# Cross-attention with routed experts: weight loads in narrower pieces, v ahead of q/k, splits off GpSimd, rank product and q/k half moved

## The chip, the cores and the metric

The kernel runs on one core of a Trainium2 chip. The metric is the device time of one execution in microseconds (us). Three runs of the kernel before took 587.17 to 587.60 us, with a median of 587.33.

## The reference, cut to what matters

Eight sequences x of 256 rows by 256 columns attend to a context of the same shape, with 16 heads of 64. Then each row goes through one of four experts, chosen by a router.

```python
xn  = layernorm(layernorm(x)) * gamma + beta          # (8, 256, 256)
q   = xn @ w_q                                        # 256 -> 1024, 16 heads of 64
k,v = split(ctx @ w_kv)                               # 256 -> 2 x 1024
p   = softmax(q * 64**-0.5 @ k.T)
x   = x + (p @ v @ w_out + b_out) * tanh(gate)
xf  = layernorm(x)
e   = argmax(xf @ Wr + br)                            # one of 4 experts per row
x   = x + relu(xf @ We1[e] + be1[e]) @ We2[e] + be2[e]
```

## The kernel before, in words

Products that need more precision than one pass gives are made of three (`three`, L1082): an operand is split into a high part (written by ScalarE) and a low part (the rest, by VectorE or GpSimd), and high by high, high by low and low by high are summed in a PSUM bank.

**Stages.** An opening loads and splits the weights and makes the operands of the first sequence. The attention part then runs over eight batches (sequences, `b`) of four groups (`gq`), numbered through as `n` from 0 to 31; a group is four heads, that is two head pairs. The groups of a batch are called first to fourth here. An end phase sorts the rows by expert and runs 19 tiles of rows through the experts.

**A group.** For group n VectorE finds the row maxima of four heads (`maxima`, L773), ScalarE takes the exponentials with the row sums (`exponentials`, L576), VectorE takes reciprocals (`inverse_sums`, L779), GpSimd multiplies (`normalise`, L470). TensorE meanwhile follows its written order (`body`, L1202): first q/k product of group n+1 (`project_qk`), a side job, transposes of heads 0 and 1 (`transpose_p`), second q/k product, side jobs, transposes of heads 2 and 3, scores of group n+1, and `attend` (p times v) of group n. ScalarE copies the transposed p out (`evacuate_pt`) and makes the high part of q/k (`qk_high`), VectorE the low part (`qk_low`). The side jobs: in the first group of a batch the first half of the output product (`out0`), the transposes of the next context (`pc`) and the rank product of two batches before (`rk0`); in the second group `out1` and the transposes of the next x (`px`); in the third and fourth the v products (`v1a`, `v1b`, `v0a`, `v0b`), the transposes for the router and the router itself.

**What sets the order.** Each engine works through its own program in order; semaphores tie them. The q/k products and all side jobs share two PSUM banks (`m_ps`, banks 6 and 7). The lists PRE, FIRST, SECOND, JOBS and LAST (L233 to L241) number them as jobs; a job takes bank `jb % 2`, and each job waits until the job two before it has been read out (`m_free`, counted in order). So the place of a job in the list decides both its bank and what it waits for.

```python
def bank_of(jb):
    return m_ps[jb % 2]
# project_qk, project_v, transposes, project_out:
wait(pe, m_free, jb - 1)
```

**The opening.** SP issues all loads in order: x of batch 0, its context, then the weights by column halves (`load_half`, L332): columns 0 to 511 of w_q and of the k part, gamma and beta, the other halves, all of v, w_out, small constants, the rest of x, the next context. The weights lie in chunks of 512 columns (CQ, CK, CV, CO). ScalarE makes the high parts in the order of SPLIT (L270 to L272); VectorE the low parts of q and k (L716), GpSimd those of v and, in the groups of batch 0, of w_out (L479). VectorE normalises x of batch 0 (`norm_a`, `norm_b`), TensorE transposes it, VectorE applies gamma and beta (`x_affine`, L733) and makes the low parts. TensorE then makes both q/k products of group 0 and its scores, waits for the low parts of v (L1198) and makes two v products.

**GpSimd** also scales the output bias by tanh(gate) (`b_out_gated`, L464), adds it to x (`add_b_out`, L456, third group) and takes the root for the normalisation (`twice_rstd`, L444, first group).

## Time and profile before

| | us |
|---|---|
| median of three runs | 587.33 |
| profiled execution | 587.47 |
| its span in the trace | 585.7 |
| TensorE matmuls busy | 526.2 (90%) |
| VectorE, ScalarE, GpSimd busy | 360.2, 302.0, 221.0 |
| mean granted TensorE clock | 0.97 of full |

The span is what the trace shows between the first and the last instruction; the execution's own time is 1.77 us longer. PE is TensorE, DVE VectorE, ACT ScalarE, POOL GpSimd, SP the engine that issues loads. In a timeline a row gives the start, the duration, the engine, the source line and the operation, with the idle time before it and what ended it in brackets; "x4" means that many instructions merged, and the duration then spans them all. The granted clock is a share of 2.4 GHz; 0.50 is 1.2 GHz.

### The profile page before, as it was taken

How to read it: one execution, taken by the hardware profiler on the slowest of the kernel's cores; microseconds unless marked ns; L12 is line 12 of the kernel's file. 1: busy time of each engine (PE TensorE's matmuls, PEld its weight loads, DVE VectorE, ACT ScalarE, POOL GpSimd, SP SyncE). 2: the span in 40 equal slices, each digit the busy share in tenths (PEclk: the TensorE clock that was granted, in tenths of full speed). 3: DMA queues.
4: the chain of work that ended last, by engine and by line, in shares of the span. 5: the costliest groups of instructions: out<-in, count | busy, mean ns of one | idle time of the engine just before them, and what ended most of it. 6: DMA issues, size and time to landing. Idle time of an engine off the chain costs nothing.

```text
span 585.7 us, 11678 instructions
## 1 busy us (share of the span) xinstructions
PE 526.2 (90%) x4202; PEld 457.0 (78%) x4202; DVE 360.2 (61%) x869; ACT 302.0 (52%) x859; POOL 221.0 (38%) x268
## 2 busy tenths in 40 slices
PE   1698999999999999999999999999725999999995
PEld 1587888889788888878878887887624889999995
DVE  4266566665765675676576567557688555555552
ACT  3477667556666656665665676566851112211121
POOL 1465345332454443355344345424321123222232
PEclk9899999999999999999999999999956899999999
DMA  8600025000000000000000000102971011111100
GB/s 284 191 20 1 2 89 218 1 2 19 1 20 19 1 11 28 2 1 19 20 1 20 1 1 2 46 2 67 365 198 38 19 37 38 40 37 43 41 20 15
DMA packets 19750, 29.00 MB, mean 50 GB/s; under 512 B 2287, under 2 KB 15984, under 8 KB 19568
## 3 DMA queue, kind: packets, MB, share of 16 engines
q1 hardware_dynamic: 12672, 14.09, 8.0%
q10 hardware_dynamic: 5344, 9.96, 4.7%
q0 software_dynamic: 1680, 4.22, 2.0%
q8 instruction: 35, 0.57, 0.4%
q14 instruction: 19, 0.16, 0.1%
HBM read 22.06 MB, written 6.60 MB: 49 GB/s over the span
## 4 chain that ended last, share of the span: by engine, by line
PE 73%; ACT 11%; DVE 10%; DMA 2%; issue 2%; POOL 1%; SPq 0%; POOLq 0%; DVEq 0%; ACTq 0%
PE bank L1086 17%; PE bank L1088 15%; PE bank L1087 15%; PE bank L1139 7%; ACT p_sb L579 7%; PE bank L1152 7%; PE bank L1125 6%; DVE qk_lo_sb L770 3%; PE bank L1304 3%; ACT qk_hi_sb L574 2%; DVE w_lo L938 1%; PE bank L1175 1%; PE bank L1113 1%; DVE neg_max L775 1%; DMA w_lo<-in_w_q 1%
## 5 line engine op out<-in xcount | busy, mean ns | idle before, releaser
L474 POOL TENSOR_TENSOR p_sb<-p_sb,inv_sum 128x512 f32<-128x512 f32 x128 | 130.7, 1042 | 159.4 <-DVE inv_sum L781 159.3
L579 ACT ACTIVATE p_sb<-bank,neg_max 128x256 f32<-128x256 f32 x256 | 117.9, 479 | 37.1 <-DVE neg_max L775 37.1
L587 ACT ACTIVATE pt_sb<-bank 128x512 f32<-128x512 f32 x128 | 70.1, 604 | 72.7 <-PE bank L1139 72.5
L775 DVE TENSOR_REDUCE neg_max<-bank 128x2 f32<-128x512 f32 x128 | 81.3, 679 | 20.3 <-PE bank L1125 20.3
L770 DVE TENSOR_TENSOR qk_lo_sb<-bank,qk_hi_sb 128x512 fp32r<-128x512 f32 x64 | 44.3, 692 | 59.8 <-ACT qk_hi_sb L574 59.8
L677 ACT ACTIVATE h1t_hi<-bank 128x512 fp32r<-128x512 f32 x38 | 20.7, 596 | 104.1 <-PE bank L1304 104.1
L1139 PE MATMUL bank<-ident,p_sb 128*128 128x128 f32 x512 | 67.3, 274 | 1.3 <-DVE o_lo L788 0.5
L1152 PE MATMUL bank<-pt_sb,v_sb 128*64 128x256 f32 x512 | 62.3, 385 | 0.0
L1139 PEld LDWEIGHTS bank<-ident,p_sb 128*128 128x128 f32 x512 | 58.5, 142 | 4.4 <-POOL p_sb L474 1.4
L574 ACT ACTIVATE qk_hi_sb<-bank 128x512 fp32r<-128x512 f32 x64 | 39.1, 611 | 35.3 <-PE bank L1088 35.3
L579 ACT ACTIVATION_READ_ACCUMULATOR p_sb<-bank,neg_max 128x1 f32 x256 | 54.0, 211 | 0.0
L544 POOL DMA_INDIRECT out_x<-y_sb,idx x19 | 19.1, 1004 | 89.1 <-DVE y_sb L1045 84.8
L1086 PE MATMUL bank<-xt_hi,w_hi 128*128 128x256 f32 x128 | 42.9, 335 | 10.6 <-DVE qk_lo_sb L770 5.4
L1152 PEld LDWEIGHTS bank<-pt_sb,v_sb 128*64 128x64 f32 x512 | 33.9, 136 | 18.0
L1086 PEld LDWEIGHTS bank<-xt_hi,w_hi 128*128 128x128 f32 x128 | 24.8, 194 | 25.2 <-issue 17.1
L1086 PE MATMUL bank<-w_hi,h1t_hi 128*128 x152 | 42.8, 281 | 1.1 <-DVE h1t_lo L1029 1.1
L1087 PE MATMUL bank<-w_lo,h1t_hi 128*128 x152 | 42.6, 280 | 0.0
L1088 PE MATMUL bank<-w_hi,h1t_lo 128*128 x152 | 42.5, 280 | 0.0
L1125 PE MATMUL bank<-qk_hi_sb 64*128 64x256 f32 x256 | 39.6, 305 | 0.5 <-DVE qk_lo_sb L770 0.5
L781 DVE RECIPROCAL inv_sum<-row_sum 128x2 f32<-128x2 f32 x128 | 20.6, 162 | 29.6 <-ACT p_sb L579 25.2
L1086 PE MATMUL bank<-wo_hi,o_hi 128*128 128x256 f32 x128 | 36.8, 288 | 0.0
L1087 PE MATMUL bank<-xt_lo,w_hi 128*128 128x256 f32 x128 | 36.7, 287 | 0.0
(145 smaller groups left out, 1386.7 us busy)
## 6 DMA issues: line engine op xcount, KB each, us to landing
w_lo<-in_we ACTq DMA_DIRECT2D x4, 1024.0 KB, 8.5
w_lo<-in_we ACTq DMA_DIRECT2D x1, 4096.0 KB, 23.8
xg<-expert_rows SPq DMA_DIRECT2D x19, 129.5 KB, 2.1
c_in<-in_ctx SPq DMA_DIRECT2D x8, 256.0 KB, 2.6
expert_rows<-xn SPq DMA_DIRECT2D x5, 388.5 KB, 8.3
x_all<-in_x SPq DMA_DIRECT2D x1, 1792.0 KB, 11.3
x_all<-in_be ACTq DMA_DIRECT2D x1, 1536.0 KB, 7.9
w_lo<-in_w_q SPq DMA_DIRECT2D x2, 512.0 KB, 6.6
```

Of the source, the lines that this page charges most:

```text
L474: g.tensor_tensor(pv, pv, rs, ALU.mult).then_inc(norm_done, 1)
L574: a.activation(qk_pair(qk_hi_sb, 2 * (n % 2) + k), bank_of(jb)[:, :], ACT.Copy).then_inc(qk_hi, 1)
L579: last = a.activation(p_sb[:, (h * TB + t) * S:(h * TB + t + 1) * S], s_ps[h][:, t * S:(t + 1) * S], ACT.Exp, bias=neg_max[:, h * TB + t:h ...
L587: a.activation(pt_sb[:, h * TB * S:(h + 1) * TB * S], t_ps[h % 2][:, :], ACT.Copy).then_inc(pt_done, 1)
L770: v.tensor_tensor(qk_pair(qk_lo_sb, slot), bank_of(qk_job(n, k))[:, :], qk_pair(qk_hi_sb, slot).bitcast(F32), ALU.subtract).then_inc(m_fre ...
L775: v.tensor_reduce(neg_max[:, h * TB:(h + 1) * TB], s_ps[h][:, :].rearrange("p (t k) -> p t k", t=TB), AX.X, ALU.max, negate=True).then_inc ...
L1086: mm(outp, lh, rh, start=first and k == 0, stop=False)
L1087: mm(outp, lh, rl, start=False, stop=False)
L1088: last = mm(outp, ll, rh, start=False, stop=final and k == n - 1)
L1125: last = mm(s_ps[2 * k + j][:, t * S:(t + 1) * S], q_of(qw, slot, j, t), k_of(kw, slot, j), start=(i == 0), stop=(i == 2))
L1139: last = nc.tensor.transpose(t_ps[h % 2][:, kt * S + t * P:kt * S + (t + 1) * P], p_sb[:, c:c + P], ident[:, :])
L1152: last = mm(o_ps[half(j), k * S:(k + 1) * S], v_sb[:, c:c + DH], pt_sb[:, ((2 * k + j) * TB + kt) * S:((2 * k + j) * TB + kt + 1) * S], st ...
```

## The change

The loads: the context of batch 0 goes ahead of x; then columns 0 to 511 of v, columns 0 to 255 of w_q and of k, gamma and beta, columns 256 to 511 of w_q and k, the other half of v, the other halves of w_q and k; the rest as before. The splits follow in pieces of those widths. All low parts of weights are VectorE's: GpSimd makes none. In the opening the context is transposed first, the first v product comes ahead of the first q/k product, and gamma and beta of batch 0 are applied on ScalarE by two ACTIVATE instructions with the function Identity. In each group `qk_high(n+1, 0)` goes ahead of the exponentials of the fourth head, and `qk_low(n+1, 0)` ahead of its reciprocal. The high part of a w_out chunk in batch 0 goes behind two copies of p, its low part to VectorE behind the second `qk_low`. The rank product follows `out0` directly, and its copy on VectorE follows the residual. `add_b_out` goes from the third to the first group, and `b_out_gated` behind the first group's products. In the diff below, `raw_piece` and the new `chunk` address the columns a to z of a chunk, `split_before(part)` is the number of pieces in SPLIT up to the end of a part, and `split_hi` and `split_lo` do for such a piece what they did for a chunk.

```diff
...
-        PRE = ("px", "pc", "qa", "qb", "v0a", "v0b")
+        PRE = ("pc", "px", "v0a", "qa", "qb", "v0b")
         FIRST = ("qa0", "qb0", "pc", "qa1", "qb1", "px", "qa2", "v1a", "qb2", "v1b", "qa3", "v0a", "qb3", "v0b")
...
                   "qa3", "v0a", "qb3", "v0b", "lg")
-        JOBS = ("qa0", "out0", "qb0", "pc", "rk0", "qa1", "out1", "qb1", "px", "qa2", "v1a", "qb2", "v1b", "tf",
+        JOBS = ("qa0", "out0", "rk0", "qb0", "pc", "qa1", "out1", "qb1", "px", "qa2", "v1a", "qb2", "v1b", "tf",
                 "qa3", "v0a", "qb3", "v0b", "lg")
-        LAST = ("qa0", "out0", "qb0", "rk0", "qa1", "out1", "qb1", "qa2", "v1a", "qb2", "v1b", "tf", "lg")
+        LAST = ("qa0", "out0", "rk0", "qb0", "qa1", "out1", "qb1", "qa2", "v1a", "qb2", "v1b", "tf", "lg")
         AFTER = ("out0", "out1", "tf", "lg", "rk")
...
             return w[:, hp * D:(hp + 1) * D]
-        SPLIT_FIRST = (CQ, CQ + 2, CK, CK + 2)
-        SPLIT_THEN = (CQ + 1, CQ + 3, CK + 1, CK + 3)
-        SPLIT = SPLIT_FIRST + SPLIT_THEN + tuple(range(CV, WCH))
-        def chunk(w, wo, c):
-            return w[:, c * CH:(c + 1) * CH] if c < CO else wo[:, (c - CO) * CH:(c - CO + 1) * CH]
+        V_FIRST = tuple((c, 0, CH) for c in (CV, CV + 2))
+        QK_A = tuple((c, 0, CH // 2) for c in (CQ, CQ + 2, CK, CK + 2))
+        QK_B = tuple((c, CH // 2, CH) for c in (CQ, CQ + 2, CK, CK + 2))
+        V_REST = tuple((c, 0, CH) for c in (CV + 1, CV + 3))
+        QK_C = tuple((c, 0, CH) for c in (CQ + 1, CQ + 3, CK + 1, CK + 3))
+        OUT = tuple((c, 0, CH) for c in range(CO, WCH))
+        SPLIT = V_FIRST + QK_A + QK_B + V_REST + QK_C + OUT
...
         def _(sp):
+            sp.dma_start(c_in[:, :].rearrange("p (t d) -> p t d", d=D),
+                         ctx[0].rearrange("(t p) d -> p t d", p=P)).then_inc(c_sem, 16)
             sp.dma_start(x_all[:, 0:TB * D].rearrange("p (t d) -> p t d", d=D),
                          x[0].rearrange("(t p) d -> p t d", p=P)).then_inc(x_in, 16)
-            sp.dma_start(c_in[:, :].rearrange("p (t d) -> p t d", d=D),
-                         ctx[0].rearrange("(t p) d -> p t d", p=P)).then_inc(c_sem, 16)
             raw = w1_raw
-            def load_half(first_chunk, src, k, arrived):
-                cols = raw[:, first_chunk * CH:(first_chunk + 4) * CH].rearrange("p (c k n) -> p c k n", c=DC, k=2)
-                sp.dma_start(cols[:, :, k, :], src.rearrange("(c p) (k n) -> k p c n", p=P, k=2)[k]).then_inc(arrived, 16)
-            load_half(CQ, w_q, 0, wq_in)
-            load_half(CK, w_kv[:, 0:INNER], 0, wk_in)
+            def load_columns(first_chunk, src, a, z, arrived):
+                cols = raw[:, first_chunk * CH:(first_chunk + 4) * CH].rearrange("p (c n) -> p c n", c=DC)
+                sp.dma_start(cols[:, :, a:z], src[:, a:z].rearrange("(c p) n -> p c n", p=P)).then_inc(arrived, 16)
+            w_k, w_v = w_kv[:, 0:INNER], w_kv[:, INNER:]
+            load_columns(CV, w_v, 0, CH, wv_in)
+            load_columns(CQ, w_q, 0, CH // 2, wq_in)
+            load_columns(CK, w_k, 0, CH // 2, wq_in)
             sp.dma_start(gamma_c[:, :], gamma).then_inc(consts_in, 16)
             sp.dma_start(beta_c[:, :], beta).then_inc(consts_in, 16)
...
+            load_columns(CQ, w_q, CH // 2, CH, wk_in)
+            load_columns(CK, w_k, CH // 2, CH, wk_in)
+            load_columns(CV, w_v, CH, INNER, wv_rest_in)
+            load_columns(CQ, w_q, CH, INNER, wqk_rest_in)
+            load_columns(CK, w_k, CH, INNER, wqk_rest_in)
             sp.dma_start(raw[:, CO * CH:WCH * CH].rearrange("p (c n) -> p c n", c=HP),
...
             twice_rstd(1)
-            def split_lo(c):
-                pool.wait_ge(whi_done, SPLIT.index(c) + 1)
-                g.tensor_tensor(chunk(w_lo, wo_lo, c), w1_raw[:, c * CH:(c + 1) * CH],
-                                chunk(w_hi, wo_hi, c).bitcast(F32), ALU.subtract).then_inc(vo_lo_done, 1)
-            for c in range(CV, CO):
-                split_lo(c)
-            b_out_gated()
             def body(b, gq, p, n, first, last):
...
                     normalise(n, h)
-                if first:
-                    split_lo(CO + gq)
+                if n == 0:
+                    b_out_gated()
                 if gq == 0:
+                    add_b_out(b)
                     if not last:
...
                     rstd_step(mv3, var_e3, rstd3, var3_done, b, rstd3_done)
-                if gq == 2:
-                    add_b_out(b)
                 if gq == 3 and b >= 2:
...
             a = nc.scalar
...
+            def first_x_affine():
+                act.wait_ge(consts_in, 32)
+                act.wait_ge(m_done, job(-1, "px") + 1)
+                for c in range(DC):
+                    last = a.activation(xt_f[:, c * S:(c + 1) * S], bank_of(job(-1, "px"))[:, c * S:(c + 1) * S],
+                                        ACT.Identity, scale=gamma_c[:, c:c + 1], bias=beta_c[:, c:c + 1])
+                last.then_inc(m_free, 1)
             def ctx_hi(jb, par):
...
                 a.activation(o_hi[:, c:c + 2 * S], o_ps[:, :], ACT.Copy).then_inc(oh_done, 1)
-            for c in SPLIT_FIRST:
-                split_hi(c, {CQ: wq_in, CK: wk_in}.get(c))
+            act.wait_ge(wv_in, 16)
+            for piece in V_FIRST:
+                split_hi(piece)
+            ctx_hi(job(-1, "pc"), 0)
+            act.wait_ge(wq_in, 32)
+            for piece in QK_A:
+                split_hi(piece)
+            act.wait_ge(m_free, job(-1, "pc") + 1)
+            first_x_affine()
             x_hi(job(-1, "px"), 0)
-            ctx_hi(job(-1, "pc"), 0)
+            act.wait_ge(wk_in, 32)
+            for piece in QK_B:
+                split_hi(piece)
+            act.wait_ge(wv_rest_in, 16)
+            for piece in V_REST:
+                split_hi(piece)
+            qk_high(0, 0)
             act.wait_ge(wqk_rest_in, 32)
-            for c in SPLIT_THEN[:2]:
-                split_hi(c, None)
-            qk_high(0, 0)
+            for piece in QK_C[:2]:
+                split_hi(piece)
             qk_high(0, 1)
-            for c in SPLIT_THEN[2:]:
-                split_hi(c, None)
-            for c in range(CV, CO):
-                split_hi(c, {CV: wv_in}.get(c))
-            act.wait_ge(gate_in, 64)
-            a.activation(tanh_c[:, :], gate_c[:, :], ACT.Tanh).then_inc(tanh_done, 1)
+            for piece in QK_C[2:]:
+                split_hi(piece)
             def body(b, gq, p, n, first, last):
...
                 exponentials(n, 2)
-                exponentials(n, 3)
-                if first:
-                    split_hi(CO + gq, wo_in if gq == 0 else None)
                 if n + 1 < NQ:
                     qk_high(n + 1, 0)
+                exponentials(n, 3)
+                if n == 0:
+                    act.wait_ge(gate_in, 64)
+                    a.activation(tanh_c[:, :], gate_c[:, :], ACT.Tanh).then_inc(tanh_done, 1)
+                    act.wait_ge(wo_in, 16)
                 evacuate_pt(n, 0)
                 evacuate_pt(n, 1)
+                if first:
+                    split_hi(OUT[gq])
                 if n + 1 < NQ:
...
             norm_a(0)
+            for piece in V_FIRST:
+                split_lo(piece)
             norm_b(0)
-            split_lo(SPLIT_FIRST[0])
-            split_lo(SPLIT_FIRST[1])
-            split_lo(SPLIT_FIRST[2])
-            dve.wait_ge(consts_in, 32)
-            x_affine(0, job(-1, "px"))
-            split_lo(SPLIT_FIRST[3])
+            ctx_low(0, job(-1, "pc"), 0)
+            for piece in QK_A:
+                split_lo(piece)
             x_low(0, 0)
-            ctx_low(0, job(-1, "pc"), 0)
-            for c in SPLIT_THEN[:2]:
-                split_lo(c)
+            v_evacuate(job(-1, "v0a"), 0, 0)
+            for piece in QK_B + V_REST:
+                split_lo(piece)
             qk_low(0, 0)
+            for piece in QK_C[:2]:
+                split_lo(piece)
             qk_low(0, 1)
-            for c in SPLIT_THEN[2:]:
-                split_lo(c)
+            for piece in QK_C[2:]:
+                split_lo(piece)
             maxima(0, 0)
             maxima(0, 1)
-            v_evacuate(job(-1, "v0a"), 0, 0)
+            v_evacuate(job(-1, "v0b"), 0, 1)
             maxima(0, 2)
...
             maxima(0, 3)
-            v_evacuate(job(-1, "v0b"), 0, 1)
             inverse_sums(0, 1)
...
                 inverse_sums(n, 2)
-                inverse_sums(n, 3)
                 if n + 1 < NQ:
                     qk_low(n + 1, 0)
+                inverse_sums(n, 3)
                 if gq < 2 and not first:
                     residual(b - 1, gq, job(b, f"out{gq}"))
+                if gq == 0 and b >= 2:
+                    ranks(job(b, "rk0"))
                 if gq == 2:
...
                     qk_low(n + 1, 1)
+                if first:
+                    split_lo(OUT[gq])
                 if gq == 0 and not last:
                     ctx_low(b + 1, job(b, "pc"), 1 - p)
-                if gq == 0 and b >= 2:
-                    ranks(job(b, "rk0"))
                 if gq == 1 and not last:
...
             pe.wait_ge(consts_set, 2)
+            pe.wait_ge(c_sem, 16)
+            transposes(job(-1, "pc"), c_in[:, :])
             pe.wait_ge(xn_done, 1)
             transposes(job(-1, "px"), xn[:, :])
-            pe.wait_ge(c_sem, 16)
-            transposes(job(-1, "pc"), c_in[:, :])
-            pe.wait_ge(wlo_done, len(SPLIT_FIRST))
+            pe.wait_ge(wlo_done, split_before(V_FIRST))
+            pe.wait_ge(m_free, job(-1, "pc") + 1)
+            project_v(job(-1, "v0a"), 0, 0, 0)
+            pe.wait_ge(wlo_done, split_before(QK_A))
             pe.wait_ge(xt_done, 1)
-            pe.wait_ge(m_free, 2)
             project_qk(0, 0)
...
             scores(0, 1)
-            pe.wait_ge(vo_lo_done, CO - CV)
-            project_v(job(-1, "v0a"), 0, 0, 0)
             project_v(job(-1, "v0b"), 0, 1, 0)
...
                 more = n + 1 < NQ
+                if n == 0:
+                    pe.wait_ge(wlo_done, split_before(QK_B))
                 if n == 1:
-                    pe.wait_ge(wlo_done, CV)
+                    pe.wait_ge(wlo_done, split_before(QK_C))
                     pe.wait_ge(gate_in, 64)
...
                     if b == 1:
-                        pe.wait_ge(vo_lo_done, WCH - CV)
+                        pe.wait_ge(wlo_done, split_before(OUT))
                     project_out(job(b, "out0"), 0, 1 - p)
+                if gq == 0 and b >= 2:
+                    pe.wait_ge(m_free, job(b, "rk0") - 1)
+                    rank(b - 2, bank_of(job(b, "rk0"))).then_inc(m_done, 1)
                 if gq == 1 and not first:
...
                     transposes(job(b, "pc"), c_in[:, :])
-                if gq == 0 and b >= 2:
-                    pe.wait_ge(m_free, job(b, "rk0") - 1)
-                    rank(b - 2, bank_of(job(b, "rk0"))).then_inc(m_done, 1)
                 if gq == 1 and not last:
...
```

## Rows read from the trace of the kernel before

**Rows 1.** The page, part 1: busy us (share of the span) and instructions of each engine

```profile
PE 526.2 (90%) x4202; PEld 457.0 (78%) x4202; DVE 360.2 (61%) x869; ACT 302.0 (52%) x859; POOL 221.0 (38%) x268
```

**Rows 2.** Waits of TensorE's matmuls from 60 to 440 us: total, times, longest

```profile
PE bank L1086 <- DVE qk_lo_sb L770: 5.0, 8, 0.7
...
PE bank L1182 <- DVE qk_lo_sb L770: 4.9, 5, 1.0
```

**Rows 3.** The chain that ended last, 0 to 14 us: start, us, what

```profile
1.84 6.47 DMA w_lo<-in_w_q
```

**Rows 4.** Timeline of the opening: start, us, engine, line; in brackets the idle time before

```profile
6.08 0.74 DVE L712 TENSOR_SCALAR xn<-x_all,mv,rstd 128x256 f32<-128x256 f32 x2 [1.22 <-POOL rstd L448]
...
8.34 2.42 ACT L559 ACTIVATE w_hi<-w_lo 128x512 fp32r<-128x512 f32 x4 [6.22 <-DMA w_lo<-in_w_q]
...
12.56 0.69 DVE L744 TENSOR_TENSOR xt_lo<-xt_f,xt_hi 128x512 fp32r<-128x512 f32 x1
...
13.34 0.47 SPq L352 DMA_DIRECT2D x_all<-in_x  x1
...
14.89 0.41 PE L1086 MATMUL bank<-xt_hi,w_hi 128*128 128x256 f32 x1
...
18.45 0.28 PE L1088 MATMUL bank<-ct_hi,w_lo 128*128 128x256 f32 x1
...
21.35 5.09 POOL L482 TENSOR_TENSOR w_lo<-w_lo,w_hi 128x512 fp32r<-128x512 f32 x4 [15.31 <-ACT w_hi L559]
...
21.56 1.28 DVE L775 TENSOR_REDUCE neg_max<-bank 128x2 f32<-128x512 f32 x2
...
26.43 0.93 POOL L468 TENSOR_SCALAR bo_b<-bo_b,tanh_c 128x256 f32<-128x256 f32 x1
...
26.49 0.80 PE L1086 MATMUL bank<-w_hi,ct_hi 128*128 128x512 f32 x1 [5.01 <-POOL w_lo L482]
...
38.29 1.89 DVE L775 TENSOR_REDUCE neg_max<-bank 128x2 f32<-128x512 f32 x3 [0.30 <-PE bank L1125]
```

**Rows 5.** Stretches of the opening: length; PE, PEld, DVE, ACT, POOL busy; PEclk; DMA; GB/s

```profile
21.40:26.50 5.10, 0.09 (x3) 0.01 (x1) 1.44 (x3) 3.34 (x12) 5.10 (x5) 0.87 0.37 122
...
26.50:32.00 5.50, 5.50 (x14) 4.39 (x15) 1.95 (x4) 1.22 (x5) 1.89 (x2) 0.50 0.00 0
```

**Rows 6.** DMA issues of the first 30 us: count, KB each, median us to landing

```profile
x_all<-in_x SPq DMA_DIRECT2D x1, 1792.0 KB, 11.3
```

**Rows 7.** Timeline of the first batch, groups 0, 1 and 2

```profile
46.47 0.66 PE L1113 MATMUL bank<-ident,xn 128*128 128x128 f32 x4 [1.61 <-DVE xn L712]
...
55.75 0.38 PE L1086 MATMUL bank<-xt_hi,w_hi 128*128 128x256 f32 x1 [0.36 <-DVE qk_lo_sb L770]
```

**Rows 8.** Groups of instructions by line and shape: busy, mean ns of one | idle before

```profile
L668 ACT ACTIVATE xgt_hi<-bank 128x256 fp32r<-128x256 f32 x19 | 7.4, 389 | 8.1 <-PE bank L1284 8.1
...
L1022 DVE TENSOR_TENSOR xgt_lo<-bank,xgt_hi 128x256 fp32r<-128x256 f32 x19 | 7.8, 414 | 0.0
...
L462 POOL TENSOR_TENSOR x_all<-x_all,bo_b 128x512 f32<-128x512 f32 x8 | 10.4, 1296 | 0.0
...
L559 ACT ACT_TABLE_LOAD x1 | 1.3, 1283 | 0.8 <-PEq L1359 0.8
...
L824 DVE TENSOR_TENSOR eq<-lgb,best 128x8 f32<-128x8 f32 x8 | 2.1, 262 | 0.3
```

**Rows 9.** Timeline, GpSimd and VectorE beside one another in the last batch

```profile
411.11 2.04 POOL L474 TENSOR_TENSOR p_sb<-p_sb,inv_sum 128x512 f32<-128x512 f32 x2 [0.28 <-DVE inv_sum L781]
...
412.23 0.94 DVE L824 TENSOR_TENSOR eq<-lgb,best 128x8 f32<-128x8 f32 x1
```

**Rows 10.** The chain that ended last, third group of batch 4: start, us

```profile
250.18 1.82 ACT p_sb L579 x8
...
252.52 0.70 DVE qk_lo_sb L770
```

**Rows 11.** Timeline, the rank product of batch 2

```profile
131.70 0.39 PE L1182 MATMUL bank<-hot,upper 128*128 128x8 f32 x2 [0.98 <-DVE qk_lo_sb L770]
```

More of the change, by code:

```diff
@@ L177, in attention_and_routed_ffn @@
             sem(n) for n in ("x_in", "x_rest_in", "wq_in", "wk_in", "wv_in", "wo_in", "consts_in", "gate_in", "b1_in"))
-        c_sem, wqk_rest_in = sem("ctx_in"), sem("wqk_rest_in")
+        c_sem, wqk_rest_in, wv_rest_in = sem("ctx_in"), sem("wqk_rest_in"), sem("wv_rest_in")
         w1_in, w2_in = sem("w1_in"), sem("w2_in")
@@ L182, in attention_and_routed_ffn @@
         whi_done, wlo_done = sem("whi_done"), sem("wlo_done")
-        vo_lo_done = sem("vo_lo_done")
         qk_hi = sem("qk_hi")
@@ L267, in wo_ap, with split_before, chunk, raw_piece @@
             return w[:, hp * D:(hp + 1) * D]
-        SPLIT_FIRST = (CQ, CQ + 2, CK, CK + 2)
-        SPLIT_THEN = (CQ + 1, CQ + 3, CK + 1, CK + 3)
-        SPLIT = SPLIT_FIRST + SPLIT_THEN + tuple(range(CV, WCH))
-        def chunk(w, wo, c):
-            return w[:, c * CH:(c + 1) * CH] if c < CO else wo[:, (c - CO) * CH:(c - CO + 1) * CH]
+        V_FIRST = tuple((c, 0, CH) for c in (CV, CV + 2))
[5 more added lines that the diff above has]
+        SPLIT = V_FIRST + QK_A + QK_B + V_REST + QK_C + OUT
+        def split_before(part):
+            return SPLIT.index(part[-1]) + 1
+        def chunk(w, wo, piece):
+            c, a, z = piece
+            return w[:, c * CH + a:c * CH + z] if c < CO else wo[:, (c - CO) * CH + a:(c - CO) * CH + z]
+        def raw_piece(piece):
+            c, a, z = piece
+            return w1_raw[:, c * CH + a:c * CH + z]
         FCH = E * DC * F // CH
@@ L554, in _, with split_hi @@
             a = nc.scalar
-            def split_hi(c, arrived):
-                if arrived is not None:
-                    act.wait_ge(arrived, 16)
-                a.activation(chunk(w_hi, wo_hi, c), w1_raw[:, c * CH:(c + 1) * CH], ACT.Copy,
-                             scale=SCALE if c < CK else 1.0).then_inc(whi_done, 1)
+            def split_hi(piece):
+                a.activation(chunk(w_hi, wo_hi, piece), raw_piece(piece), ACT.Copy,
+                             scale=SCALE if piece[0] < CK else 1.0).then_inc(whi_done, 1)
+            def first_x_affine():
[5 more added lines that the diff above has]
+                last.then_inc(m_free, 1)
             def ctx_hi(jb, par):
@@ L635, in body @@
                 if b == 1 and gq == 0:
-                    act.wait_ge(wlo_done, CV)
-                    act.wait_ge(vo_lo_done, WCH - CV)
+                    act.wait_ge(wlo_done, len(SPLIT))
                     for e in range(E):
@@ L714, in standardise, with split_lo @@
                 return last
-            def split_lo(c):
-                dve.wait_ge(whi_done, SPLIT.index(c) + 1)
-                if c < CK:
-                    v.scalar_tensor_tensor(out=chunk(w_lo, wo_lo, c), in0=w1_raw[:, c * CH:(c + 1) * CH], scalar=SCALE,
-                                           in1=chunk(w_hi, wo_hi, c).bitcast(F32), op0=ALU.mult,
-                                           op1=ALU.subtract).then_inc(wlo_done, 1)
-                else:
-                    v.tensor_tensor(chunk(w_lo, wo_lo, c), w1_raw[:, c * CH:(c + 1) * CH],
-                                    chunk(w_hi, wo_hi, c).bitcast(F32), ALU.subtract).then_inc(wlo_done, 1)
+            def split_lo(piece):
+                dve.wait_ge(whi_done, SPLIT.index(piece) + 1)
+                hi = chunk(w_hi, wo_hi, piece).bitcast(F32)
+                if piece[0] < CK:
+                    v.scalar_tensor_tensor(out=chunk(w_lo, wo_lo, piece), in0=raw_piece(piece), scalar=SCALE,
+                                           in1=hi, op0=ALU.mult, op1=ALU.subtract).then_inc(wlo_done, 1)
+                else:
+                    v.tensor_tensor(chunk(w_lo, wo_lo, piece), raw_piece(piece), hi,
+                                    ALU.subtract).then_inc(wlo_done, 1)
             def norm_a(b):
```

4 lines of the change are left out of this document (removed).

## The prediction

> **What bounds the kernel now.** I read the page first: TensorE is busy for 526.2 of 585.7 us [rows 1]. In the attention part its order of work is the path, so the change is worth what it takes out of TensorE's gaps there, plus whatever the opening saves before the steady part. Next I read the waits of TensorE between 60 and 440 us: eight waits of projections on the low part of q/k, 5.0 us in sum, and five waits of the rank product on the same work, 4.9 us [rows 2]. The rest of that list belongs to the end phase, which the change leaves alone. Then the opening, as a timeline and in stretches [rows 3 to 5]: TensorE starts on q/k at about 14.1 us, ends the scores at 21.4, and stands until 26.49, because GpSimd makes the four low parts of the v weights from 21.35 to 26.44. In that gap its clock falls: the granted clock is 0.87 of full on average from 21.4 to 26.5 and 0.50 (1.2 GHz) from 26.5 to 32, so both v products run at half rate.
>
> **The change, part by part.** I measure the opening at one point, the first row maximum of group 1: 38.29 us now [rows 4].
>
> Loads: the first 512 KB weight load was third in SP's queue and landed 6.47 us after its issue, at 8.31 us [rows 3]. The half of v now stands third with the same size, so I take 8.3. The quarters of q and k come fourth and fifth and add up to the next 512 KB. SP issues three more transfers at 0.47 us each; behind them stands the rest of x, issued at 13.34 and landing 11.3 us later, at 24.6 [rows 4, 6]. VectorE needs it at about 25.3 in the new order; I cost this at nothing, and at up to 0.7 if that cover of 0.7 is gone.
>
> ScalarE: two v pieces at 0.60 (2.42 for four [rows 4]) to 9.5, the high part of ctx to 10.1. VectorE waits for those pieces ahead of the normalisation, which so ends at about 11.0 (10.2 plus 0.74) instead of 6.8 [rows 4]. Queued behind that wait are the ctx low part and the q/k splits; on TensorE the x transposes wait for it. They take 0.66 at full rate [rows 7], about 1.1 at half rate: 12.1. Then two affine steps on ScalarE. This form is not in the trace; the nearest is a 128x256 copy at 0.389 [rows 8], the costliest bound a table load of 1.283 before and after it [rows 8]. Copy, Exp, Tanh and Relu all run behind the single table load of the trace, so I take 0.4 each and no load: 12.9. High part 13.6, low part (0.69 [rows 4]) 14.3.
>
> TensorE: the first v product needs ctx and the v pieces, ready by 11.7, and follows the x transposes directly: six matmuls at about 0.42 (twice the 0.21 of 256 columns, from the 17 intervals between the starts at 14.89 and 18.45 [rows 4]) fill 12.1 to 14.7. q/k starts at 14.7, 0.6 later than now. Before, its matmuls rose from 0.41 to 0.28 at about 18.3, behind work that had run since 14.1 [rows 4]; here work runs since 11.0 and q/k comes behind the v product, so I take full rate for q/k: 12 matmuls at some 0.12, a little over half of 0.21, end at 16.3, the next 12 at 17.7. At half rate throughout they end at 17.3 and 19.8.
>
> VectorE now does all weight splits. A 256-column low part is 0.414 alone [rows 8] and 0.33 in a row, a 512-column one 0.64 in a row [rows 4]. After the copy of the first v (15.6): four small and two large to 18.2, q/k low 18.8, two splits 20.0, q/k low 20.7, two splits 21.9. So the first maxima come at 21.9, 0.3 later than now [rows 4]. The gain is behind them: scores end at 21.5, the second v product, at full rate, at 22.9, its copy at 23.8, the other maxima by 25.2. GpSimd normalises from 24.7 to 28.8 at 1.04 a head (2.04 for two [rows 9]); transposes, the second projection (which needs q/k low at 27.1) and the new ctx transposes run until 30.0, the scores give the maximum a start at 31.1, and VectorE, with a w_out split and the ctx low part, is free at 31.5.
>
> One cost is hidden there. At 412.23 a tiny 128x8 operation of VectorE with two SBUF operands took 0.94 us; it ended at 413.17, as the GpSimd product running from 411.11 to 413.15 ended [rows 9], while the line's eight take 0.262 on average [rows 8], so 0.17 for the other seven. The moved w_out split has two SBUF operands as well and would be wanted at 30.2, while GpSimd scales the bias (0.93 [rows 4]) and then adds it (1.296 [rows 8]) until 31.05. So I add 0.85: maximum at 32.35, gain **5.9**. The Trainium skill, "SBUF — State Buffer", section "SBUF: two separate sides", states that VectorE operations with two SBUF inputs and GpSimd operations exclude each other for a whole instruction; the row agrees, and it speaks against moving splits to VectorE. By that rule the sum below is 570.4, without it 569.5. In groups 1 to 3 of the batch the split comes when GpSimd idles, and VectorE waits 0.64 or more for scores there; cost nothing, at most 0.6 each without that cover.
>
> First batch, groups 1 to 3: the w_out high part (some 0.5, a little less than a v piece) and the last head's exponential (0.91, half of 1.82 [rows 10]) no longer stand ahead of q/k high. In group 1 TensorE waits 1.61 for the x normalisation [rows 7]; that now follows the last reciprocal, so 0.87 of it goes and 0.74 stays. In groups 2 and 3 a wait of 0.36 each [rows 7] goes. Sum **1.6**, bounds 0.4 and 2.3.
>
> Steady part, third group of a batch: exponentials end at 252.00, q/k low at 253.22, TensorE had waited 0.73 [rows 2, 10]. With q/k high 0.9 earlier the low part ends at 252.3; TensorE arrives at 252.5. Of the 5.0 us, 0.36 is counted above; **4.65** goes (batches 1 to 7). The margin is 0.2, so the bound below is 3. What is late next: the fourth head's normalisation, by up to 0.85, but TensorE transposes it more than 2 us after it.
>
> Rank: it shared a bank with the second q/k product and so waited for its low part, 0.98 each in batches 2 to 6 [rows 2, 11]; TensorE's transposes of heads 2 and 3, the scores and the attention product queued behind it. Now it follows the first output product and shares the bank of the first q/k product, whose low part is done during the output product's 2.9 us. The next q/k product needs the residual, ready 0.7 after the output product; rank and two transposes take 1.4. **4.9** goes; below, 4. The bias addition moves from the third to the first group on GpSimd, ahead of a reciprocal root that is needed about 10 us later: nothing, at most 1.3 once if that cover fails.
>
> Sum: 5.9 + 1.6 + 4.65 + 4.9 = 17.05. The profiled execution took 587.47, 1.77 over its span and 0.14 over the median of 587.33. 587.47 - 17.05 = **570.4 us**. Bounds: the opening gives 3 (half-rate clock through q/k, v landing 1.2 late) to 7.5; together 10.4 to 19.5, or 577 to 568.
>
> **The rivals.**
> A, the opening gives little: VectorE carries twelve weight chunks' splits instead of eight, and the v half may land with its four neighbours at about 9.9 (1.6 later) while TensorE is still at half rate through q/k (2.0 to 2.5). Against it stands the third place in the queue. 5.9 - 4 leaves 1.9: 574.4, to 577 with the lower bounds. Chance 0.11.
> B, a new wait takes the place of the removed q/k and rank waits: the small margin of 0.2 in the third group, or GpSimd's products. Then the opening and the first batch alone remain: 587.47 - 7.5 = 580.0. For it: GpSimd's first two products leave TensorE only some 0.4 us in that group. Against: they don't move. Chance 0.06.
> C, slower: ScalarE now waits for the first q/k product ahead of the fourth head's exponential, in every group. If that product's end decides, the fourth head's normalisation slips, and with it TensorE's last transpose. Price: 0.62 for q/k high and 0.7 for q/k low in 31 groups, 40 us when no slack covers it, less the 12.4 from opening, first batch and rank: 615. It decides once the slip exceeds the slack of more than 2 us. Chance 0.04.
> D, the end phase swallows it, if its loads land at a fixed time. They are issued within group 30 and so move along. 587.3, chance 0.02.
>
> **How the numbers follow.** My forecast has 0.77 and its own range of 568 to 575. The range reaches over A, leaving out B to D and a part of each tail: 567 to 577. About 0.2% (1.2 us) is what a measurement here can tell from no change. Faster: forecast, A and B, 0.94; same: D, 0.02; slower: C, 0.04.
>
> **What would show it.** First maximum of group 1 near 32.3; matmuls of q/k at full rate, and a granted clock of 1.00 through the second v product, with no fall to 0.50 before the end phase; no wait of the rank product on q/k low; no wait of the third group's q/k product; group 1's wait for x normalised near 0.7; the w_out split of group 0 stretched beyond 0.69. I am wrong if TensorE shows a new wait on GpSimd's fourth product, a second table load, or a maximum of group 1 after 35.

## The result, and the profile after

The changed kernel takes 565.42 us (median of 4 runs, 564.65 to 566.87) beside 587.25 for the kernel before (4 runs): ratio 0.9635, 95% interval 0.9609 to 0.9661. That is 21.8 us faster, where 17.05 were forecast, and below the range of 567 to 577. The profiled execution of it took 566.87, over a span of 565.2.

The page, part 1, of the changed kernel (busy us, share of the span, instructions):

```profile
PE 522.0 (92%) x4202; PEld 455.8 (81%) x4202; DVE 363.4 (64%) x879; ACT 304.8 (54%) x865; POOL 212.2 (38%) x260
```

TensorE's instructions are the same in number and its busy time is 4.2 us less [rows 1]; the rest of the gain is idle time that went. Its waits from 26 to 60 us (total, times, longest) are these, and from 60 to 384 us the same view lists none, where the kernel before had 9.9 us of them [rows 2]:

```profile
PE bank L1163 <- DVE o_lo L810: 0.8, 1, 0.8
PE bank L1137 <- DVE xn L734: 0.6, 1, 0.6
PE bank L1163 <- POOL p_sb L489: 0.3, 1, 0.3
```

The opening of the changed kernel, from its timelines (start, us, engine, line; idle time before in brackets):

```profile
8.36 1.15 ACT L561 ACTIVATE w_hi<-w_lo 128x512 fp32r<-128x512 f32 x2 [6.25 <-DMA w_lo<-in_w_kv]
...
12.27 1.02 ACT L569 ACTIVATE xt_f<-bank,beta_c,gamma_c 128x256 f32<-128x256 f32 x2 [1.04 <-PE bank L1137]
...
14.07 0.63 PE L1112 MATMUL bank<-w_hi,ct_lo 128*128 128x512 f32 x1
14.78 0.55 PE L1110 MATMUL bank<-xt_hi,w_hi 128*128 128x256 f32 x1
15.13 0.41 PE L1111 MATMUL bank<-xt_lo,w_hi 128*128 128x256 f32 x1
...
15.52 0.28 PE L1110 MATMUL bank<-xt_hi,w_hi 128*128 128x256 f32 x1
...
21.50 1.28 DVE L797 TENSOR_REDUCE neg_max<-bank 128x2 f32<-128x512 f32 x2
...
24.48 4.04 POOL L489 TENSOR_TENSOR p_sb<-p_sb,inv_sum 128x512 f32<-128x512 f32 x4 [17.13 <-DVE inv_sum L803]
...
29.53 1.28 POOL L477 TENSOR_TENSOR x_all<-x_all,bo_b 128x512 f32<-128x512 f32 x1
...
29.94 1.41 DVE L745 TENSOR_TENSOR wo_lo<-w_lo,wo_hi 128x512 fp32r<-128x512 f32 x1
...
31.88 1.87 DVE L797 TENSOR_REDUCE neg_max<-bank 128x2 f32<-128x512 f32 x3
```

The first v product fills the time to 14.7 at the lower rate; the fourth q/k matmul behind it already runs at 0.28. The first maximum of group 1 stands at 31.88 instead of 38.29 [rows 4]. The windows (length; PE, PEld, DVE, ACT, POOL busy; PEclk; DMA share; GB/s) show no fall of the clock, where the kernel before had 0.87 and 0.50 [rows 5]:

```profile
22.00:26.00 4.00, 2.86 (x21) 2.48 (x19) 3.59 (x11) 3.57 (x14) 1.52 (x2) 1.00 0.23 80
26.00:32.00 6.00, 5.66 (x59) 4.99 (x58) 3.57 (x9) 4.45 (x12) 5.74 (x7) 1.00 0.15 49
```

To see where the rest came from, I subtracted the start of each group's first row maximum after from that before, group by group (from the timelines of VectorE):

| place | forecast us | measured us |
|---|---|---|
| opening, to group 1 | 5.9 | 6.41 |
| first batch, groups 1 to 3 | 1.6 | 2.35 |
| third group of batches 1 to 6 | 0.73 each | 0.92 each |
| fourth group of batches 1 to 6 | 0 | 0.10 each |
| last batch, to its last group | 0.27 | 0.53 |
| rank product, batches 2 to 6 | 0.98 each | 1.25 each |
| all, to the last group | 17.05 | 21.70 |

Behind that the profiled execution, the slowest of the four, lost 1.1 again (587.47 - 566.87 = 20.6). Its clock fell within the last group, where the kernel before kept 1.00 to past 420 us. The group's last matmul of p times v ended 12.07 behind its first row maximum, where it had ended 10.80 behind it in the kernel before:

```profile
385.00:390.00 5.00, 4.46 (x44) 3.37 (x42) 3.62 (x8) 4.20 (x18) 2.63 (x3) 1.00 0.87 310
390.00:395.00 5.00, 4.48 (x26) 3.99 (x24) 3.02 (x9) 4.89 (x11) 3.63 (x4) 0.66 0.98 347
```

### The profile page after: what moved, and what is told of

It reads as the page before. It is cut to its first block, busy times and chain, and to the rows that moved or that the text cites. A ratio compares the mean times of both kernels' runs of the same rounds, so it can differ in the third digit from the quotient of the medians.

```text
span 565.2 us, 11689 instructions
## 1 busy us (share of the span) xinstructions
PE 522.0 (92%) x4202; PEld 455.8 (81%) x4202; DVE 363.4 (64%) x879; ACT 304.8 (54%) x865; POOL 212.2 (38%) x260
## 4 chain that ended last, share of the span: by engine, by line
PE 88%; DVE 5%; ACT 2%; DMA 2%; issue 1%; POOL 1%; SPq 0%; POOLq 0%; DVEq 0%; ACTq 0%
PE bank L1110 18%; PE bank L1111 17%; PE bank L1112 17%; PE bank L1176 10%; PE bank L1163 10%; PE bank L1149 9%; PE bank L1330 3%; PE bank L1137 2%; PE bank L1199 1%; ACT p_sb L590 1%; DVE w_lo L962 1%; DMA w_lo<-in_w_kv 1%; PE bank L1310 1%; DVE w_lo L745 1%; DMA expert_rows<-stage,pos_i 0%
## 5 line engine op out<-in xcount | busy, mean ns | idle before, releaser
L585 ACT ACTIVATE qk_hi_sb<-bank 128x512 fp32r<-128x512 f32 x64 | 38.6, 604 | 24.1 <-PE bank L1112 21.7
L1111 PE MATMUL bank<-wo_lo,o_hi 128*128 128x256 f32 x128 | 36.6, 286 | 0.0
L1112 PE MATMUL bank<-wo_hi,o_lo 128*128 128x256 f32 x128 | 36.5, 285 | 0.0
```

Source lines behind the costliest of these rows:

```text
L585: a.activation(qk_pair(qk_hi_sb, 2 * (n % 2) + k), bank_of(jb)[:, :], ACT.Copy).then_inc(qk_hi, 1)
L1111: mm(outp, lh, rl, start=False, stop=False)
L1112: last = mm(outp, ll, rh, start=False, stop=final and k == n - 1)
```

## The experiments

Totals scatter here: the kernel before gave 583.4 to 588.1 in the runs beside the experiments. The first maxima in the traces scatter by a few hundredths once the opening is passed, so the parts are read from them. In the opening of the changed order, what varies is mostly the landing of the first weights: from the start of ScalarE's first split to group 1's first maximum it took 23.52 and 23.50 in two traces of the same kernel. For edits that act only in group 0, I count from that group's own first maximum (21.50 to 31.88): 10.38 and 10.37 in the same two.

**Rank product alone** (before, with this):

```diff
-JOBS = ("qa0", "out0", "qb0", "pc", "rk0", "qa1", ...
+JOBS = ("qa0", "out0", "rk0", "qb0", "pc", "qa1", ...
...
+rank(b - 2, ...)          # TensorE: behind project_out(out0)
+ranks(job(b, "rk0"))      # VectorE: behind residual
```

> The kernel before with the rank product alone moved (TensorE, VectorE and the bank list). Five batches have it. Theory 1 (the step of the prediction: a wait is worth the idle time that the trace shows ahead of the waiting matmul, 0.98 us each): 4.9 us less. Theory 2 (a wait is worth the distance from the start of the last matmul ahead of it to the start of the waiting one, less what the same work takes undisturbed: 2.05 - 0.43 - 0.36 = 1.26 each): 6.3 us less, and the gain stands between the first maxima of group 0 and group 1 of batches 2 to 6.

Measured: 1.25 or 1.26 in each of batches 2 to 6, between the first maxima of groups 0 and 1, and no other step over 0.03 behind the opening; 579.45 beside 585.76, ratio 0.9895 (0.9868 to 0.9923). Theory 1 falls, theory 2 stands. The rows of batch 4, first of the kernel before and then of the changed kernel, show the arithmetic:

```profile
230.38 0.60 PE L1113 MATMUL bank<-ident,c_in 128*128 128x128 f32 x4
231.96 0.39 PE L1182 MATMUL bank<-hot,upper 128*128 128x8 f32 x2 [0.98 <-DVE qk_lo_sb L770]
...
232.43 1.07 PE L1139 MATMUL bank<-ident,p_sb 128*128 128x128 f32 x8
```

```profile
213.73 0.28 PE L1206 MATMUL bank<-hot,upper 128*128 128x8 f32 x2
...
214.09 1.07 PE L1163 MATMUL bank<-ident,p_sb 128*128 128x128 f32 x8
...
216.44 0.60 PE L1137 MATMUL bank<-ident,c_in 128*128 128x128 f32 x4
216.87 0.60 PE L1163 MATMUL bank<-ident,p_sb 128*128 128x128 f32 x4
```

The transposes of c_in need 0.43 until the next work starts (216.44 to 216.87), though their row says 0.60. Before, the next transposes started 2.05 behind them. The rank product itself takes 0.36 in its new place. 2.05 - 0.43 - 0.36 = 1.26. The idle time of 0.98 starts at the modelled end of the transposes, 0.17 behind the point where undisturbed work would have started, and does not contain the slower start of the rank product (0.47 from start to next start instead of 0.36).

**The q/k half alone** (before, with this):

```diff
-exponentials(n, 3)
-qk_high(n + 1, 0)
+qk_high(n + 1, 0)
+exponentials(n, 3)
...
-inverse_sums(n, 3)
-qk_low(n + 1, 0)
+qk_low(n + 1, 0)
+inverse_sums(n, 3)
```

> The kernel before with the first half of q/k alone put ahead of the fourth head's exponential (ScalarE) and reciprocal (VectorE). Theory 1 (idle time of the waits): 4.65 us less in batches 1 to 7 and 0.36 to 1.1 in the first batch, 5.0 to 5.8 in all. Theory 2 (start to start): 0.92 in the third group of each of batches 1 to 6, about 0.1 more a batch behind it, 0.5 in batch 7, 6.7 in all, and 0.6 to 1.5 in the first batch: 7.3 to 8.2. A rival of both: the third group gains because the bias addition left it, so that the q/k half alone gives 5 or less.

Measured: 0.48 in the third group of batches 1 to 6 and 0.10 behind it; 2.07 in the first batch; 579.85, ratio 0.9909 (0.9883 to 0.9935). By the first maxima that is 6.1 in all behind the opening, between the two theories. The rival that I had put last named the right cause, but its size of 5 or less is missed too. Half of what the changed kernel gains in the third group needs the bias addition out of it. Waits of TensorE from 60 to 395 us, and the third group of batch 4:

```profile
PE bank L1182 <- DVE qk_lo_sb L770: 4.9, 5, 1.0
PE bank L1113 <- DVE qk_lo_sb L770: 3.3, 6, 0.6
```

```profile
248.25 1.04 POOL L474 TENSOR_TENSOR p_sb<-p_sb,inv_sum 128x512 f32<-128x512 f32 x1 [0.36 <-DVE inv_sum L781]
...
248.68 2.06 DVE L712 TENSOR_SCALAR xf<-stage,mv,rstd 128x256 f32<-128x256 f32 x2
...
249.25 1.34 POOL L462 TENSOR_TENSOR x_all<-x_all,bo_b 128x512 f32<-128x512 f32 x1
...
250.66 0.68 DVE L770 TENSOR_TENSOR qk_lo_sb<-bank,qk_hi_sb 128x512 fp32r<-128x512 f32 x1
...
251.48 0.63 PE L1113 MATMUL bank<-ident,xf 128*128 128x128 f32 x4 [0.55 <-DVE qk_lo_sb L770]
```

VectorE's normalisation of xf, about 0.4 each alone, is held until GpSimd's work ends: read one by one, its two instructions take 0.76 (to 249.44; the GpSimd product ends at 249.29) and 1.38 (to 250.74; the addition ends at 250.59). The second q/k low part queues behind it, and TensorE waits 0.55 for that. The wait that the change removes at the first q/k product had covered this one.

**The bias addition alone** (before, with this):

```diff
-if gq == 2:
-    add_b_out(b)
 if gq == 0:
+    add_b_out(b)
```

> The kernel before with the bias addition alone moved to the first group. As the prediction costs it: nothing, each group's first maximum where it was (after taking off what the first weights land earlier or later). If the addition's place is worth 0.44 a batch by itself: 3.1 less by the last group. If it is worth that only beside the q/k half (there the x normalisation of VectorE took 2.06 instead of 1.09 and TensorE waited 0.55 for the low part behind it; before, the wait for the first low part lies ahead and covers it): nothing in the steady part.

Measured: no step above 0.04 anywhere (0.21 over all 31 groups); one run, 585.8 beside 585.61. By itself the addition's place is worth nothing. The groups of VectorE's normalisation (busy, mean ns of one | idle before), here and in the kernel before, show that it nevertheless frees the instruction:

```profile
L711 DVE TENSOR_SCALAR xf<-stage,mv,rstd 128x256 f32<-128x256 f32 x16 | 5.8, 407 | 1.1 <-POOL rstd L454 1.1
```

```profile
L712 DVE TENSOR_SCALAR xf<-stage,mv,rstd 128x256 f32<-128x256 f32 x16 | 10.6, 703 | 1.1 <-POOL rstd L454 1.1
```

**The changed kernel with the bias addition back in the third group** (the reverse of that edit):

> The changed kernel with the bias addition alone put back into the third group. Theory of the shared port: in group 0 of the first batch the w_out split no longer runs beside the addition and takes about 0.7 instead of 1.41, so the first maximum of group 1 comes at about 31.2 instead of 31.88; elsewhere nothing: 0.6 us faster than the changed kernel, 564.8 beside 565.4. Rival (the addition beside VectorE in the third group costs 0.1 to 0.2 a batch): 0.7 to 1.4 slower in batches 0 to 6, so the same as the changed kernel or up to 0.8 slower.

Measured: both mechanisms act, each in its place, but the rival's is larger than its 0.1 to 0.2 a batch. From the first maximum of group 0 to that of group 1 it takes 9.63 instead of 10.38, so 0.75 less, and 0.43 to 0.45 is lost in the third group of each of batches 1 to 6. Counted from group 0's first maximum, 1.99 in sum is lost by the last group; 566.70, ratio 0.9679 (0.9652 to 0.9707). The w_out split of group 0 now takes 0.68 instead of 1.41.

**The opening alone** (the changed kernel with the rank product, the q/k half and the bias addition put back):

> The changed kernel with the rank product, the q/k half and the bias addition put back: the opening alone. If the parts add up, 6.4 us less than before at the first maximum of group 1, and some 0.7 more if the bias addition stretched the w_out split there (shared port); in groups 1 to 3 of the first batch between 0 (all of the 2.35 belongs to the q/k half) and 1.7 (all but 0.6 belongs to the moved splits). In all 6.4 to 8.8 less than before. Theory 1 and 2 say the same here.

Measured: 6.74 at group 1, with the first weights landing 0.43 later than in the changed kernel's trace (9.63 from group 0's first maximum, so the stretched w_out split is gone here too), 2.15 in the rest of the first batch, then nothing; 577.62, ratio 0.9860 (0.9833 to 0.9888). In the first batch the parts do not add up: the opening alone gives 2.15, the q/k half alone 2.07, both together 2.35. They act on the same waits: in either trace the two of 0.36 are gone, and the 1.61 for x normalised is down to 0.78 (q/k half) and 0.39 (opening).

**The v low parts alone** (before, with the four low parts made by VectorE):

```diff
-for c in range(CV, CO):      # GpSimd
-    split_lo(c)
...
+for c in range(CV, CO):      # VectorE, behind its own eight
+    split_lo(c)
 maxima(0, 0)
```

> The kernel before with one thing of the opening alone: the four low parts of the v weights are made by VectorE behind its own splits instead of by GpSimd. VectorE ends them at about 24.2 (21.6 and four at 0.64) instead of GpSimd's 26.44, its first maxima slip by 2.6, the first v product starts at 24.2 instead of 26.49. Group 1's first maximum: 2.3 earlier than 38.29 (36.0) if the v products still run at half rate, 3.3 to 3.8 (34.5 to 35.0) if the shorter gap keeps the clock up. The rest of the 6.4 is then the order, v ahead of q/k.

Measured: 3.97 at group 1, nothing behind it; one run, 583.16 beside 586.47. The v product starts at 23.40, and TensorE's matmuls of it slow down in the middle:

```profile
23.40 0.50 PE L1086 MATMUL bank<-w_hi,ct_hi 128*128 128x512 f32 x1 [2.64 <-DVE w_lo L721]
23.73 0.39 PE L1087 MATMUL bank<-w_lo,ct_hi 128*128 128x512 f32 x1
...
24.27 0.63 PE L1086 MATMUL bank<-w_hi,ct_hi 128*128 128x512 f32 x1
...
27.61 0.39 PE L1088 MATMUL bank<-w_hi,ct_lo 128*128 128x512 f32 x1
```

The granted clock was 0.76 from 22 to 26 us and 0.87 from 26 to 32: the shorter gap cost less clock than the 5.01 before, but not none. In traces of the opening before, the maximum of group 1 varied from 37.51 to 38.30, so the 3.97 is good to 0.8. Taking GpSimd's splits away is half of the 6.4 at the least.

**v product behind q/k** (the changed kernel, with both v products behind the scores):

```diff
-PRE = ("pc", "px", "v0a", "qa", "qb", "v0b")
+PRE = ("pc", "px", "qa", "qb", "v0a", "v0b")
```

> The changed kernel with the first v product behind the scores again, as before. Prediction's view of the order (the clock is brought up by the v product, q/k then at full rate): q/k at half rate for 2.0 to 2.5 more, two v products behind the scores, the first maximum of group 1 at 32.6 to 34 instead of 31.88. Rival (VectorE's splits set the first maxima, so the order on TensorE is covered until the copies of v): at most 0.5 later, or nothing.

Measured: 25.20 from the landing instead of 23.52, so 1.68 later, and 1.70 at the last group (386.84 beside 385.01, less 0.13 for the landing); 566.98, ratio 0.9681 (0.9651 to 0.9711). The prediction's view holds, with 1.68 where it would have had 0.7 to 2.1. TensorE at the start of q/k, and the window around it:

```profile
15.04 0.55 PE L1110 MATMUL bank<-xt_hi,w_hi 128*128 128x256 f32 x1 [2.78 <-DVE xt_lo L766]
15.39 0.41 PE L1111 MATMUL bank<-xt_lo,w_hi 128*128 128x256 f32 x1
15.61 0.41 PE L1112 MATMUL bank<-xt_hi,w_lo 128*128 128x256 f32 x1
```

```profile
14.00:18.00 4.00, 2.96 (x14) 2.99 (x15) 3.24 (x7) 2.36 (x8) 0.00 (x0) 1.00 1.10 360
```

All 24 matmuls of q/k follow one another at 0.21 instead of 0.12. The 1.68 holds the slower q/k and the later place of the first v product together; this run does not part the two.

**Whole-width loads and splits** (the changed kernel, with the first q and k loads 512 columns wide, split whole, and their second pieces gone):

```diff
-QK_A = tuple((c, 0, CH // 2) for c in (CQ, CQ + 2, CK, CK + 2))
+QK_A = tuple((c, 0, CH) for c in (CQ, CQ + 2, CK, CK + 2))
```

> The changed kernel with whole 512-column loads and splits of q and k instead of 256-column ones. ScalarE's splits ahead of the affine: 2.4 instead of 1.32, VectorE's ahead of q/k: 2.5 instead of 1.4 to 1.6, and twice the bytes ahead of q/k. If these set the start of q/k: it starts 1.0 to 1.6 later (15.8 to 16.4 instead of 14.78). What is left of it at group 1's first maximum: nothing if VectorE stays the bound to the first maxima (it does the same splits, only earlier), 1 to 1.6 if not. My choice: 0.3 to 1.0 later.

Measured: q/k starts at 15.50 instead of 14.78, and group 1's first maximum stands at 31.82, 23.51 from the landing: nothing is left of it. My choice of 0.3 to 1.0 was wrong. VectorE has the same splits to do before the first maxima either way. 566.09, ratio 0.9669 (0.9639 to 0.9699). The narrower pieces, first in the list of the change, bring nothing that shows.

**The first affine on VectorE** (the changed kernel, `x_affine` ahead of the four low splits in place of ScalarE's two steps):

> The changed kernel with the first affine back on VectorE, behind the low part of ctx. It then runs beside the tail of ScalarE's splits: two steps at some 0.35 to 0.5, ahead of the four low splits. If the affine's place on ScalarE matters: the high and low part of x come up to 0.3 earlier and the splits 0.7 later, so q/k starts up to 0.7 later. At group 1's first maximum, where VectorE sets the pace: 0 to 0.7 later than 31.88, counted from the landing of the first weights.

Measured: 23.88 from the landing, 0.36 later; one run, 563.76. The first weights landed 0.85 earlier in this execution, so part of the 0.36 may be other work that waits for x and not for weights; the affine's place is worth 0.36 at most as the trace has it.

**The first batch's bias addition later** (the changed kernel, `add_b_out` of batch 0 in its third group):

```diff
-if gq == 0:
+if gq == (2 if b == 0 else 0):
     add_b_out(b)
```

> The changed kernel with the bias addition of the first batch alone back in the third group, where there is no x normalisation of the end part to meet it. Shared port: the w_out split of group 0 takes 0.69 instead of 1.41, group 1's first maximum comes 0.7 earlier counted from the landing of the first weights, and no 0.44 a batch is lost: 0.7 faster than the changed kernel, about 564.7. Rival (the w_out split of the third group now meets the addition instead): the gain is given back, 565.4.

Measured: 9.63 from group 0's first maximum to group 1's (21.34 to 30.97) instead of 10.38, so 0.75 less. Group 1 gives 0.06 of it back, and the later gains are kept: from group 0's first maximum to the last group's it takes 0.64 less than in the changed kernel (22.50 gained by the last group instead of 21.70, of which 0.16 lies ahead of group 0); 564.98, ratio 0.9639 (0.9609 to 0.9670), too wide to show 0.8 in the totals. TensorE's wait of 0.8 for o_lo, listed above, is gone too. The w_out split there:

```profile
29.77 0.68 DVE L746 TENSOR_TENSOR wo_lo<-w_lo,wo_hi 128x512 fp32r<-128x512 f32 x1
```

**The changed kernel again, and a version to beat it:**

> The changed kernel once more, as the measure for the next one on the same chip: 565.4.

> The changed kernel with the first batch's bias addition in the third group and, in group 0, the w_out high part ahead of ScalarE's copies of the transposed probabilities and its low part ahead of VectorE's second q/k low part, in VectorE's gap from 26.9 to 29.2. GpSimd still normalises until 28.5 there: by the shared port the low part is stretched or shifts a product by some 0.4, but both end before the q/k low part at 29.3. Then group 1's first maximum comes 0.7 earlier by the bias and 0.3 to 0.6 more by the split: 30.6 to 30.9 instead of 31.88, 564.4 to 564.7 beside the changed kernel's 565.4. If the split holds up q/k low instead: the 0.7 alone or less.

The bias edit as above, and:

```diff
+if n == 0:                 # ScalarE, ahead of evacuate_pt; VectorE, ahead of qk_low(n + 1, 1)
+    split_hi(OUT[gq])
...
+if n == 0:
+    split_lo(OUT[gq])
```

Measured on one chip: the changed kernel 565.46 (565.10 to 566.62), ratio 0.9646 (0.9631 to 0.9661); the new version 564.16 (563.44 to 564.24), ratio 0.9615 (0.9602 to 0.9629). No run of the one reaches into the runs of the other: this version is faster than both kernels. But the gain is the bias addition's. The two profiled executions are 1.00 apart, and 0.68 of that lies between group 0's first maximum and the last group's, where the bias addition alone gave 0.64; 0.16 lies ahead of it, in the landing of the weights, and 0.16 behind it. The earlier split gives 0.23 at group 1 (9.40 from group 0's first maximum instead of 9.63), not 0.3 to 0.6, and group 1 gives it back: from its first maximum to that of group 2 it takes 9.86 (30.59 to 40.45) instead of 9.64 (30.97 to 40.61), as TensorE's wait for x normalised grows there from 0.6 to 0.8.

```profile
24.16 4.54 POOL L489 TENSOR_TENSOR p_sb<-p_sb,inv_sum 128x512 f32<-128x512 f32 x4 [17.55 <-DVE inv_sum L806]
...
27.11 0.69 DVE L748 TENSOR_TENSOR wo_lo<-w_lo,wo_hi 128x512 fp32r<-128x512 f32 x1 [0.45 <-ACT wo_hi L562]
...
30.59 1.89 DVE L800 TENSOR_REDUCE neg_max<-bank 128x2 f32<-128x512 f32 x3 [0.30 <-PE bank L1154]
```

This time VectorE was first (27.11), and GpSimd's four products took 4.54 instead of 4.04: the fourth, from 27.16, took 1.54 instead of 1.04. VectorE now waits 0.30 for TensorE's scores ahead of its maximum; that GpSimd's delay is behind them I only infer from the order of the work.

## Why the prediction was right or wrong

**The step that failed** is the price of the two kinds of wait in the steady part. Each was priced by the idle time in front of the waiting matmul, 4.65 for q/k and 4.9 for the rank product, and each had a lower bound but no room above. The runs showed 6.7 and 6.3. Together that is 3.4 more than forecast, of the 4.65 between 17.05 and 21.70; the first batch brings 0.75 and the opening 0.5. The upper end of the bounds (7.5 + 2.3 + 4.65 + 4.9 is 19.35, not 19.5) could so not reach the measured 21.7.

**The opening** came as forecast in its order and nearly in size. The v half landed at 8.3, no second table load appeared, q/k ran at full rate from its fourth matmul on, and the w_out split was stretched to 1.41 beside the bias addition. Two affine steps took 1.02 instead of 0.8. The maximum stood at 31.88 instead of 32.35: GpSimd began at 24.48 instead of 24.7 and all behind it came 0.2 to 0.5 earlier. The term of 5.9 was 0.5 too small. Rival A had no part in it. "Half-rate clock through q/k" does happen in the order with q/k first (24 matmuls at 0.21), and v ahead of it is what avoids it.

**First batch:** 2.35 instead of 1.6. Group 1's wait for x normalised is 0.6 where 0.74 was said to stay. The mechanism was right; the waits of 0.36 were taken at their idle time and gave 0.65 and 0.61.

**Rank:** "4.9 goes" failed most plainly. Where and why was right, and the wait is gone; the size was 6.3, because the idle time in [rows 11] was taken for the wait's price. The five equal steps of the experiment on it show that.

**q/k half:** "4.65 goes" was 6.7, on two counts. The wait of 0.73 was worth 0.92 by starts: from the transposes to the next q/k product it takes 1.77 in the kernel before and 0.86 in the changed one, as the rows of the third group of batch 4 show:

```profile
251.49 1.03 PE L1139 MATMUL bank<-ident,p_sb 128*128 128x128 f32 x8
253.26 0.39 PE L1086 MATMUL bank<-xt_hi,w_hi 128*128 128x256 f32 x1 [0.73 <-DVE qk_lo_sb L770]
```

```profile
235.90 1.03 PE L1163 MATMUL bank<-ident,p_sb 128*128 128x128 f32 x8
236.76 0.39 PE L1110 MATMUL bank<-xt_hi,w_hi 128*128 128x256 f32 x1
```

And the fourth group held a wait of 0.10 that no row lists, since the transposes' modelled end covers it. From the transposes to the next q/k product it takes 0.87 before and 0.79 after there, and the experiment with the q/k half alone gains it too.

**Bias addition:** "nothing" failed as a price, though not in the total. Alone it is worth nothing (0.04 a step at most), beside a moved q/k half it is worth 0.43 to 0.45 in each third group, and in the first group it costs 0.75 once, which the opening's term holds as 0.85. The prediction credited all of the third group to the q/k half. Rival B was partly right about the place: without this move, a new wait of 0.55 stands there.

**Shared port:** the rule behind the prediction's hidden cost, that VectorE and GpSimd hold one another up, was used for the w_out split and left out for the normalisation of xf, in the same kernel. It was read from a row on an operation with two SBUF operands; xf is normalised from one, with a mean and a factor per row. The Trainium skill, "SBUF — State Buffer", section "SBUF: two separate sides", names a second case, a VectorE operation in a mode that uses both ports, and says that whichever engine starts first keeps the pair for the whole instruction. The traces agree with the second half: 2.06 for two instructions that take 0.81 undisturbed, and in the last version GpSimd's 4.54 instead of 4.04. That the normalisation ran in such a mode no run here shows.

**End phase:** nothing of C or D. The clock fell ahead of the end phase, in the last group, which the prediction had ruled out. It fell there in both profiles of the changed kernel, where the last matmul of p times v ended 12.07 and 11.90 behind the group's first maximum, and kept 1.00 there in those of all the others, the two improved ones included, where it ended 10.79 to 10.81 behind it. With the same instructions and the same idle times of 0.5 around it, I have no cause for it; it stays open.

## What to carry to other kernels

Price a wait of TensorE by starts: from the start of the last work ahead of it to the start of the waiting matmul, less the same distance where nothing waits. The idle time between rows was 0.2 to 0.3 short here, at every wait that went. Before a wait is written off as saved, list what else in that stretch runs late under its cover, and move both or gain half; parts that remove the same wait do not add.

## What the runs showed of the hardware

A normalisation of VectorE with one data operand in SBUF (128x256, about 0.41 alone) was held by a GpSimd product to 0.76 and by a GpSimd addition to 1.38. With q/k first, TensorE was at the level of 1.2 GHz from the start: the x transposes took 1.11, where the same four take 0.66 later, and the q/k matmuls of 256 columns ran at a spacing of 0.21 to 20.09 us, in a window whose granted clock reads 1.00. With the v product ahead, the spacing reached 0.12 at about 15.5 us. The traces hold no record of the clock before 21.01 us with q/k first, 15.46 in the changed kernel and 18.35 in the kernel before, which is where the spacing changes; the column reads 1.00 where there is no record. So a column of 1.00 does not prove the full rate; the spacing does. After the gap of 2.64 in the experiment on the v low parts the first matmuls ran at full rate and those from 24.27 to 27.26 at half.
